# Scaling of unit 2's attention values moved between the two routing items in VectorE's order

## The diff under test

In VectorE's list `t_score` stands behind `q_o21` and `q_o20` instead of ahead of them. Nothing else differs: the same instructions with the same operands run on every engine. `t_score` waits for ScalarE's exponential of the gap, `q_o21` and `q_o20` for their product and for the reciprocals that a DMA has spread over the partitions.

```diff
 DVE_ORDER = """
-    q_m13<< q_m10<< q_o1<<< t_cum<<< a_xn f_k<< f_q0<< t_keep<<< t_score<<< q_o21<<< q_o20<<< q_m20<< q_m23<<
+    q_m13<< q_m10<< q_o1<<< t_cum<<< a_xn f_k<< f_q0<< t_keep<<< q_o21<<< q_o20<<< t_score<<< q_m20<< q_m23<<
     t_rank<<< q_m21<< q_r1<< a_pva< q_m22<< f_q1<< a_x2< f_q2<< a_va a_st> t_wo<< a_sa t_row<<< q_r2<< q_m02<
```

## What the kernel has to compute

```python
h = layernorm(x) * (1 + ca) + sa
x = x + ga * attention(h, W, b)                      # one head
h = layernorm(x) * (1 + cb) + sb
# block: 16 query heads of 64, 4 key heads
q, k, v = rope(rms(h) @ wq), rope(rms(h) @ wk), rms(h) @ wv
p = softmax(causal(q @ k.T) / 8)
h2 = h + (p @ v) @ wo
# router
vals, idx = top_k(xf @ router_w + router_b, 2)       # xf = rms(h2)
scores = softmax(vals)
pos = cumsum(cumsum(one_hot(idx), axis=0), axis=1)
emask = one_hot(idx) * (pos < cap)                   # a token keeps an expert only if there is a place
m = max(assign)                                      # one expert per token
y = gelu((xf @ w2[m]) * (xf @ w1[m])) @ w3[m]
out = sum(where(kept, y, xf) * scores)
x = x + gb * (h2 + out)
```

## Where the time went without the edit

| what | before |
|---|---|
| time, median of 3 | 686.2 us (684.45 to 687.41) |
| profiled execution, its own time | 684.46 us |
| its span | 682.7 us |
| TensorE matmul busy | 602.7 us (88%) |
| VectorE busy | 517.8 us (76%) |
| ScalarE busy | 481.8 us (71%) |
| GpSimd busy | 289.0 us (42%) |
| chain that ended last | PE 66%, DVE 17%, issue 6%, ACT 6% |
| same product (L1183, unit 1) in two following bodies | starts at 301.62 and 334.72 us |

### Profiler output for the unedited kernel

How to read it: one execution, slowest core, us unless ns; L and a number is a source line. 1 busy time by engine, 2 the same in 40 slices (tenths; PEclk the granted TensorE clock), 3 DMA queues, 4 the chain that set the end, 5 groups by cost and what they waited for, 6 DMA issues and landing times.

```text
span 682.7 us, 18365 instructions
## 1 busy us (share of the span) xinstructions
PE 602.7 (88%) x5741; PEld 487.7 (71%) x5741; DVE 517.8 (76%) x1662; ACT 481.8 (71%) x1808; POOL 289.0 (42%) x428
## 2 busy tenths in 40 slices
PE   4638799999999999999999999999999998529993
PEld 2526678787777787878787868787877766329993
DVE  3528468698888888888888888888887873557883
ACT  1344689888888888787878888888888786006552
POOL 1205143344445454544453635353543531324774
PEclk9859799999999999999999999999999999859997
DMA  6999020203030303040313121121303022237720
GB/s 178 268 393 370 11 82 4 84 9 106 11 113 10 114 10 115 13 111 25 99 29 95 36 88 44 58 66 37 80 27 88 21 77 65 58 90 197 213 85 4
DMA packets 72382, 61.20 MB, mean 90 GB/s; under 512 B 6950, under 2 KB 66034, under 8 KB 72288
## 3 DMA queue, kind: packets, MB, share of 16 engines
q1 hardware_dynamic: 68992, 52.79, 26.1%
q0 software_dynamic: 3296, 7.25, 2.9%
HBM read 37.66 MB, written 24.02 MB: 90 GB/s over the span
## 4 chain that ended last, share of the span: by engine, by line
PE 66%; DVE 17%; issue 6%; ACT 6%; DMA 2%; POOL 1%; SPq 1%; POOLq 0%; DVEq 0%; ACTq 0%
PE scores L646 10%; PE ring L669 10%; PE ring L689 9%; PE ring L740 8%; PE ring L614 7%; PE scores L796 5%; ACT probs L856 3%; DVE turned L1246 3%; DVE turned L1247 2%; PE ring L699 2%; PE ring L804 2%; PE scores L640 2%; PE ring L730 2%; PE ring L711 2%; DVE attnT L1187 2%
## 5 line engine op out<-in xcount | busy, mean ns | idle before, releaser
L856 ACT ACTIVATE probs<-scores,negmax 128x128 f32<-128x128 f32 (+1 forms) x512 | 209.7, 447 | 10.9 <-PE ring L669 6.0
L1160 DVE TENSOR_REDUCE negmax<-scores 128x2 f32<-128x512 f32 (+1 forms) x192 | 124.6, 678 | 44.6 <-PE scores L646 44.6
L875 ACT COPY probsT<-ring 128x512 f32<-128x512 f32 x192 | 112.2, 600 | 24.4 <-PE ring L669 23.7
L669 PE MATMUL ring<-ident,probs 128*128 128x128 f32 x768 | 112.2, 277 | 12.1 <-DVE attnT L1187 8.3
L856 ACT ACTIVATION_READ_ACCUMULATOR probs<-scores,negmax 128x1 f32 x512 | 119.2, 233 | 0.0
L1008 POOL TENSOR_TENSOR qT<-turned 128x256 f32<-128x256 f32 x128 | 91.2, 733 | 63.4 <-DVE turned L1247 63.3
L669 PEld LDWEIGHTS ring<-ident,probs 128*128 128x128 f32 x768 | 89.7, 144 | 24.5 <-DVE attnT L1187 13.2
L646 PE MATMUL scores<-kT,qT 32*128 32x128 f32 (+1 forms) x2048 | 100.4, 339 | 1.9 <-ACT scores L868 1.9
L646 PEld LDWEIGHTS scores<-kT,qT 32*128 32x128 f32 x2048 | 82.0, 192 | 23.7 <-issue 19.2
L689 PE MATMUL ring<-probsT,vtok 128*64 128x256 f32 (+1 forms) x640 | 94.1, 432 | 0.0
L614 PE MATMUL ring<-xrT,wqkv_sb 128*128 128x256 f32 x320 | 84.3, 389 | 0.0
(11 more groups left out here) (201 smaller groups left out, 1040.8 us busy)
## 6 DMA issues: line engine op xcount, KB each, us to landing
spread<-reciprocals_of_sums SPq DMA_DIRECT2D x128, 128.0 KB, 3.3
expert_rows<-zeros SPq DMA_DIRECT2D x4, 3104.0 KB, 15.7
h<-expert_rows SPq DMA_DIRECT2D x20, 194.0 KB, 2.7
base_all<-expert_rows SPq DMA_DIRECT2D x19, 194.0 KB, 2.9
mod_in<-modulation_rows SPq DMA_DIRECT2D x16, 192.0 KB, 3.5
w_sb<-in_L_ffn_w SPq DMA_DIRECT2D x24, 128.0 KB, 2.9
x_in<-in_L_attn_x SPq DMA_DIRECT2D x16, 128.0 KB, 3.2
xf<-modulation_rows SPq DMA_DIRECT2D x16, 128.0 KB, 5.3
```

Source lines behind the costliest of these rows:

```text
L669: last = tr(bank[:, at:at + P], probs[p][:, kv, first:first + P], ident[:, :])
L856: last = nc.scalar.activation(probs[p][:, kv, m * nk:(m + 1) * nk], scores[kv][:, m * nk:(m + 1) * nk], ACT.Exp, bias=negmax[p][:, kv, m:m ...
L875: emptied(nc.scalar.copy(probsT[unit(u, n)[1]][:, kv, :], bank_of(f"q_T{u}{kv}", n)[:, :]), f"q_T{u}{kv}", n)
L1160: v.tensor_reduce(negmax[p][:, kv, 0:len(groups)], scores[kv][:, :].rearrange("p (g t) -> p g t", g=len(groups)), AX_X, ALU.max, negate=Tr ...
```

## On the chip

Faster: a run takes 1.4% less time than it did.

The kernel after takes 676.6 us (median of 4 runs, 674.08 to 678.8) where the kernel before takes 686.81 us (4 runs, 684.45 to 687.7): ratio 0.9863, 95% interval 0.9826 to 0.9899, 10.2 us less by the medians and 7 to 12 us by the interval. The profiled execution took 678.8 us, with a span of 677.0 us. It is the slowest of the four after, while the profiled one before (684.46 us) was about as fast as the fastest of its four (684.45 us), so the two traces differ by less than the medians do.

The account below looks back on a forecast made before the run. TensorE's wait for PSUM banks that VectorE's unit 2 products empty was taken to bind; 8.3 us of idle plus 0.2 us in each of some 12 bodies gave about 11 us less: 675.5 us, between 671.5 and 681.5.

Parts of the forecast that it names:

- What bound the kernel: Mid-kernel, TensorE's probability transposes wait for PSUM banks emptied by unit 2's products; these come 1.16 us earlier, ending the wait.
- The size per body: At the eight transposes a body loses about 0.9 us: 0.72 us standing before them, and 1.25 instead of 1.04 inside.
- The sum: Whole kernel: 8.3 us of TensorE idle plus 0.2 us in each of some 12 bodies, about 11 us gained.
- the other side: Later scores and unmoved maxima delay ScalarE and GpSimd; TensorE loses 0.3 us net over 16 bodies: 691 us; slower, chance 0.03.
- VectorE as the next limit: VectorE's 0.98 us wait for the output projection limits the gain; TensorE arriving 0.9 us earlier nearly uses it up, but fits.
- GpSimd alone takes the scores and has slack: Routing scores come about 1.3 us later in a body; only GpSimd takes them, and it has slack.

Follow-up runs that it names:

- the filler: Against the kernel after, seven small operations of the routing item's shapes, on scratch and constants, put ahead of unit 2's two products: 693.08 us, ratio to before 1.0107.

## Looking back

### Why the prediction was right

**What bound the kernel: right.** The prediction said that TensorE's transposes of the probabilities wait for the PSUM banks that VectorE's two products of unit 2 empty, and that the routing item of seven small operations ahead of those products sets this wait. The trace after has no such wait: TensorE's idle time before these transposes fell from 12.1 to 3.3 us. With only one of the two products put ahead of the routing item the kernel took 687.5 us, ratio 1.002 to before, since the other bank still came free late (0.90 us of wait at the second four transposes). With the changed order and seven other small operations of 1.16 us in front of the products, the wait was back at 0.71 us and a body took 33.1 us as before; the kernel took 693.1 us, with nearly all of its excess over before behind the full loop. So the main cause of the gain, from 686.8 to 676.6 us, is that both banks come free 1.16 us earlier in VectorE's order; a full body fell from 33.10 to 32.02 us, 10.8 us in ten bodies.

**The size per body: too small.** The prediction took the wait as 0.72 us of idle time plus 1.25 - 1.04 = 0.21 us inside the transposes, 0.9 us a body. Measured start to start it was 1.10 us: 0.22 us inside, as said, but 0.88 us ahead of them (from the transposes of `xn` to these, 309.84 - 308.74 = 1.10 us before and 304.63 - 304.41 = 0.22 us after). The profile's idle time of 0.72 us begins at the reported end of the transposes of `xn` (308.74 + 0.38 = 309.12 us), while in the kernel after the next transposes start 0.16 us ahead of that end (304.63 us, where 304.41 + 0.38 = 304.79). The Trainium skill, Perfetto Trace Analysis, section Tensor Engine Instruction (MATMUL, LD_WEIGHTS), says that TensorE's reported end is worked out from a model and not observed; the 0.16 us between the two readings here agree with that.

**The sum: close, in part by luck.** The 11 us were 8.3 us of idle time in the whole kernel plus 0.2 us in each of some 12 bodies, about 0.9 us a body. In fact ten bodies gave 1.08 us each, and the three behind them 0.89 us together, where the wait for the products had been only 0.42 us each on TensorE: 11.65 us in all. Just behind the 14th residual sum TensorE now waited 0.58 us for ScalarE's exponentials, which is most of the 0.75 us by which the next body grew. The chain comes there over VectorE's maxima and ScalarE. So the other side that the prediction had named, that maxima which do not move hold the exponentials back, came true in this one place, for 0.58 us.

**VectorE as the next limit: wrong.** VectorE was said to limit the gain, as it had only 0.98 us to spare before the residual sum. That spare time is indeed used up: the sum now starts with no wait, at 313.71 us, just behind the end of TensorE's projection. But this binds nothing. TensorE's transposes came 1.10 us earlier, more than the 0.98 us, and a body still became 1.08 us shorter. In the middle of the kernel after the chain lies on TensorE alone, which is busy for 32.01 of the 32.01 us of a body, while VectorE is busy for 28.53 us and still waits 1.6 us for TensorE's scores and 0.6 us for unit 1's products. The next limit is TensorE's own work.

**"GpSimd alone takes the scores and has slack": wrong in the last body.** The later routing scores were priced at nothing. That holds while the loop is full. In the last body the residual sum waits for GpSimd's four operations on the base rows, which wait for the routing scores: 7.95 us from unit 1's product to the sum, and 6.99 us both before and with the old order for the last two batches alone (that kernel took 675.3 us, not told apart from 676.6 us by its time). The cost is 0.96 us once. The prediction had named later scores that hold GpSimd back as the way to the other side, with 5 us over 16 bodies; this part of it happens in one body alone and costs a fifth of that.

**The rest of what was given back** in the profiled execution lies in the first part of the last body: TensorE ran at half its clock there for longer than before, and that part took 2.81 us more (told below). With the 0.96 us for GpSimd this is the 3.77 us by which the last body grew. Predicted were 675.5 us, measured 676.6 us. In single traces 11.65 us of gain, where 11 had been forecast, less the 0.75 and 0.96 us leave 9.9 us, against 10.2 us between the medians: a body's gain taken too low and the run-out not counted nearly cancel, which is luck. The 2.81 us stand in the trace with the old order for the last two batches too (that part took 15.65 us there, 15.60 after, 12.79 before). The 0.95 us at the start do not: it took 120.36 us there, 121.51 after and 120.56 before. How much of these, and of the 0.48 us at the end, the other executions of the kernel after have is not known.

### What to carry to other kernels

Where buffers go round in a fixed order, the engine that empties them should do so before small work that nobody waits for soon: seven operations of together 1.16 us in front of two copies cost 1.1 us of each body. Take the worth of such a move from starts to starts on the waiting engine, check that every bank in the row comes free earlier (one alone gave nothing), and stop when the waiting engine has no idle time left (here TensorE, 32.01 of 32.01 us). Look at the last body apart, since an item with slack in the full loop can be the chain when the loop runs out.

### What the runs showed of the hardware

TensorE's clock near the end of the loop was not the same in all orders. The windows of the kernel after, with the granted clock as PEclk:

```profile
core 0: us, PE busy (x) PEld busy (x) DVE busy (x) ACT busy (x) POOL busy (x), PEclk, DMA share, GB/s
...
558.10:562.60 4.50, 1.41 (x11) 0.73 (x9) 2.17 (x11) 4.34 (x21) 1.52 (x3) 0.92 0.01 3
562.60:567.70 5.10, 5.10 (x23) 2.88 (x23) 0.43 (x1) 0.38 (x2) 1.49 (x2) 0.50 0.57 140
567.70:571.30 3.60, 3.60 (x19) 3.27 (x19) 1.65 (x13) 1.32 (x4) 0.00 (x0) 0.50 0.37 108
571.30:573.70 2.40, 2.40 (x22) 1.37 (x21) 0.00 (x0) 0.92 (x2) 0.00 (x0) 0.84 0.49 144
```

and of the kernel before at the same work:

```profile
568.00:572.50 4.50, 1.80 (x10) 0.93 (x8) 2.17 (x11) 3.98 (x21) 1.48 (x3) 0.87 0.01 3
572.50:577.80 5.30, 4.83 (x31) 3.07 (x31) 0.77 (x2) 1.35 (x3) 1.54 (x2) 0.79 0.46 126
577.80:580.90 3.10, 3.10 (x31) 2.09 (x31) 1.31 (x12) 1.65 (x4) 0.00 (x0) 1.00 0.41 123
```

Behind 4.5 us in which TensorE was busy for only 1.4 us, it ran at 0.50 of its full 2.4 GHz, so at 1.2 GHz, over the next 8.7 us and into the window behind them (0.84), while it was busy all the time. Before, the clock was 0.79 over 5.3 us and then full. In the kernel with the old order for the last two batches it was 0.50 over the same work, again 8.7 us. In the kernel with one product ahead it was 0.53 for 3.6 us and then full, though there too TensorE had been busy for only 1.4 of the 4.5 us in front. In the kernel with the filler it lay between:

```profile
571.50:576.10 4.60, 1.98 (x11) 1.13 (x10) 2.17 (x11) 3.97 (x21) 1.61 (x3) 0.79 0.02 6
576.10:580.00 3.90, 3.90 (x18) 1.90 (x18) 0.00 (x0) 0.74 (x2) 1.41 (x2) 0.50 0.50 131
580.00:582.50 2.50, 2.50 (x19) 2.29 (x18) 1.82 (x11) 0.59 (x1) 0.00 (x0) 0.80 0.52 154
```

From the 15th residual sum to unit 1's last product it took 15.60 us after (558.14 to 573.74) and 12.79 us before (568.09 to 580.88), 2.81 us more. With the old order for the last two batches it took 15.65 us, with one product ahead 12.79 us, with the filler 13.46 us. The time of this part thus goes with the length of the slow stretch in all five traces, and not with the order in the last batches. Both traces with the shorter bodies have the longest stretch, but these are single traces of each; whether the change brings it about is open, and no run was made for it. The Trainium skill, TensorE: Matmul & The Clock Gate, Part 1, describes a gate that halves TensorE's clock by how busy it has been of late; the fall behind the idle stretch agrees with it. What sets how long the clock stays low is not shown here.
